# Four-byte plan rows, and six count-matrix steps set amid a group's eight tile products

## What was changed

The three rows hold four-byte integers in place of two-byte ones, and a load takes eight of them in place of sixteen. On ScalarE and TensorE each loaded value goes through one register operation (the maximum with 1) before it is used. In pass 2, from group 10 on, TensorE puts one step behind each of the first six tile products of a group, and the rest of the group's steps behind the eighth.

```diff
-LOAD_REGS = 16
+LOAD_REGS = 8
...
-        window_row, tile_row = (G[0:1, (1 + i) * (STEPS + 1):(2 + i) * (STEPS + 1)].bitcast(U16) for i in range(2))
-        done_row = G[0:1, 3 * (STEPS + 1):3 * (STEPS + 1) + WINDOWS].bitcast(U16)
+        window_row, tile_row = (G[0:1, (1 + i) * (STEPS + 1):(2 + i) * (STEPS + 1)].bitcast(I32) for i in range(2))
+        done_row = G[0:1, 3 * (STEPS + 1):3 * (STEPS + 1) + WINDOWS].bitcast(I32)
...
+            done_held = [s.alloc_register(f"done_held{j}") for j in range(LOAD_REGS)]
...
                         s.load(done_regs, done_row[:, w:w + LOAD_REGS])
-                        steps_done = [s.snap(r, min_val=1, max_val=STEPS) for r in done_regs]
+                        for held, r in zip(done_held, done_regs):
+                            s.reg_alu(held, r, 1, ALU.max)
+                        steps_done = [s.snap(r, min_val=1, max_val=STEPS) for r in done_held]
...
+            window_held = [pe.alloc_register(f"window_held{j}") for j in range(LOAD_REGS)]
...
                     pe.load(window_regs, window_row[:, i:i + LOAD_REGS])
-                    window_of[:] = [pe.snap(r, min_val=1, max_val=WINDOWS) for r in window_regs]
+                    for held, r in zip(window_held, window_regs):
+                        pe.reg_alu(held, r, 1, ALU.max)
+                    window_of[:] = [pe.snap(r, min_val=1, max_val=WINDOWS) for r in window_held]
...
                         last = mm(window_at(k, c, j), rows[:, r, :], onehot[:, r, :], start=True, stop=True)
+                        if k == 2 and c > STEP_FROM and j < LEAD:
+                            adjacency_step(steps_by(c - 1) + j)
                     last.then_inc(multiplied[h], 1)
...
-                        for i in range(steps_by(c - 1), steps_by(c)):
+                        for i in range(steps_by(c - 1) + (LEAD if c > STEP_FROM else 0), steps_by(c)):
                             adjacency_step(i)
```

## The computation

```python
def _L2_gnn_ref(x, edge_index, W_agg, W_root, b):
    def _sage_layer(x, src, dst, Wl, Wr, bias, n_nodes):
        msg_sum = jax.ops.segment_sum(x[src], dst, num_segments=n_nodes)
        cnt = jax.ops.segment_sum(jnp.ones((src.shape[0], 1), x.dtype), dst, num_segments=n_nodes)
        mean = msg_sum / jnp.maximum(cnt, 1.0)
        return mean @ Wl + x @ Wr + bias
    src, dst = (edge_index[0], edge_index[1])
    n = x.shape[0]
    for i in range(N_LAYERS - 1):
        x = _sage_layer(x, src, dst, W_agg[i], W_root[i], b[i], n)
        x = jax.nn.relu(x)
    x = _sage_layer(x, src, dst, W_agg[-1], W_root[-1], b[-1], n)
    return x
```

## Baseline

| | before |
|---|---|
| time, median of 3 (lowest to highest), us | 8583.79 (8570.0 to 8593.24) |
| the profiled execution's own time, us | 8586.09 |
| its span, us | 8584.3 |
| its mean granted TensorE clock | 0.711 |
| VectorE busy, whole span, us | 5173.0 (60%) |
| TensorE matmul busy, whole span, us | 5052.5 (59%) |
| GpSimd busy, whole span, us | 4849.7 (56%) |
| stretch 2390 to 3910 us: VectorE, TensorE, ScalarE, GpSimd busy, us | 981.20, 764.34, 657.47, 665.28 |
| the same stretch: granted clock, DMA share | 0.68, 0.37 |

### Profiler output for the unedited kernel

The page is one execution under the profiler, slowest core; times in us unless marked ns, Lnnn a source line. Parts: engine busy times, 40 slices in busy tenths (PEclk is TensorE's granted clock), DMA queues, the critical chain, the costliest instruction groups (busy, mean ns, idle before and its releaser), DMA issues.

```text
span 8584.3 us, 104266 instructions
## 1 busy us (share of the span) xinstructions
PE 5052.5 (59%) x25856; PEld 3304.9 (38%) x25856; DVE 5173.0 (60%) x17135; ACT 2007.6 (23%) x3703; POOL 4849.7 (56%) x5045
## 2 busy tenths in 40 slices
PE   5655556666444544548999987353374542673532
PEld 3444433333322222224444444253342542443532
DVE  7786567777566666662000139684477862697844
ACT  6666644444234444442000000000000000100000
POOL 6777657777544444440000037777677777677774
PEclk8777767777666666678999985676555765656765
DMA  6555557777233333336878852342123321233311
GB/s 185 157 154 156 154 163 203 201 202 201 60 120 132 129 135 136 128 142 248 291 273 297 289 181 86 112 119 56 43 80 117 117 79 37 72 107 108 114 52 33
DMA packets 728922, 1217.02 MB, mean 142 GB/s; under 512 B 109340, under 2 KB 547085, under 8 KB 714832
## 3 DMA queue, kind: packets, MB, share of 16 engines
q1 hardware_dynamic: 552716, 847.76, 29.5%
q0 software_dynamic: 161120, 311.32, 14.0%
q10 hardware_dynamic: 14688, 53.48, 1.6%
HBM read 865.31 MB, written 346.85 MB: 141 GB/s over the span
## 4 chain that ended last, share of the span: by engine, by line
POOL 47%; issue 23%; PE 19%; DVE 7%; DVEq 2%; DMA 1%; ACT 1%; SPq 0%; POOLq 0%; ACTq 0%
POOL RO L997 26%; POOL RO L967 17%; PE PS L1499 12%; PE PS L1436 3%; PE PS L1456 2%; POOL nd L980 2%; POOL at_first L973 2%; DVE bn L2049 1%; DVE cut_row L2050 1%; DVE acc L1935 1%; DVE shared L2050 1%; DVEq L2045 1%; POOL acc L1014 0%; PE PS L1346 0%; DVEq L2046 0%
## 5 line engine op out<-in xcount | busy, mean ns | idle before, releaser
L997 POOL DMA_INDIRECT RO<-table,src_t x2346 | 2244.3, 957 | 1999.7 <-DMA table<-H 1251.0
L967 POOL DMA_INDIRECT RO<-table,src_t x2346 | 2262.9, 965 | 1524.5 <-issue 725.2
L1935 DVE TENSOR_TENSOR acc<-acc,PS 128x128 f32 x3910 | 1093.5, 280 | 1078.2 <-PE PS L1539 745.8
L1539 PE MATMUL PS<-RO 128*128 128x128 f32 x3060 | 686.8, 415 | 1155.6 <-DMA RO<-table,src_t 1128.5
L1539 PEld LDWEIGHTS PS<-RO 128*128 128x128 f32 x3060 | 634.1, 316 | 1201.0 <-DMA RO<-table,src_t 1175.9
L2150 DVE TENSOR_SCALAR RO<-PS,loc_t,shared 128x128 f32<-128x128 f32 x2346 | 939.8, 402 | 0.6
L1456 PE MATMUL PS<-RO 128*128 128x128 f32 x3128 | 607.6, 374 | 395.5 <-DMA RO<-table,src_t 380.8
L1456 PEld LDWEIGHTS PS<-RO 128*128 128x128 f32 x3128 | 580.4, 284 | 484.3 <-DMA RO<-table,src_t 459.3
L2049 DVE TENSOR_SCALAR bn<-work,shared 128x128 bf16<-128x128 int16 x1567 | 409.5, 261 | 489.5 <-issue 454.8
L1436 PE MATMUL PS<-shared,bn 128*128 128x392 bf16 x784 | 293.3, 459 | 687.9 <-DVE shared L2050 415.2
L1119 ACT ACTIVATE H<-PS 128x392 f32<-128x392 f32 x784 | 392.8, 501 | 893.6 <-PE PS L1436 719.9
(11 more groups left out here) (382 smaller groups left out, 8787.0 us busy)
## 6 DMA issues: line engine op xcount, KB each, us to landing
GT<-adjacency SPq DMA_DIRECT2D x126, 1792.0 KB, 7.2
adjacency<-H SPq DMA_DIRECT2D x98, 1568.0 KB
RO<-adjacency SPq DMA_DIRECT2D x42, 1792.0 KB, 7.2
RO<-table,src_t POOLq DMA_INDIRECT x4692, 3.1
staged<-RO ACTq DMA_DIRECT2D x102, 512.0 KB
H<-staged SPq DMA_DIRECT2D x102, 512.0 KB
soft_rows<-shared SPq DMA_DIRECT2D x196, 256.0 KB
H<-soft_rows SPq DMA_DIRECT2D x98, 512.0 KB, 3.9
```

Of the source, the lines that this page charges most:

```text
L967: pool.indirect_dma_start(rows[:, h * HT + j, :], None, table[k % 2], at(src_t[:, t:t + 1]))\
L997: pool.indirect_dma_start(rows[:, g % 2 * HT + j, :], None, table[k % 2], at(src_t[:, t:t + 1]))\
L1539: last = mm(PS[:, o:o + D], block[:, j * D:(j + 1) * D], onehot[:, h * HT + j, :], start=True, stop=True)
L1935: tt(at, at, window_at(k, c, j), ALU.add).then_inc(added[h], 1 if j < n - 1 else HT - n + 1)
```

## Measured

The kernel now needs 2.3% less time.

| | before | changed |
|---|---|---|
| time, median of 4, us | 8585.96 | 8385.83 (8380.31 to 8396.91) |
| span of the profiled execution, us | 8584.3 | 8383.9 |
| first to last mask (starts), us | 2392.7 to 3906.0: 1513.3 | 2394.7 to 3703.6: 1308.9 |

The ratio is 0.9771 with a 95% interval of 0.9754 to 0.9788: 200 us faster. The forecast was 8260 us, in 8180 to 8340 us. All of the gain lies where the steps are made: that stretch is 204 us shorter.

A forecast was written before the change was run, and what follows sets the result against it. VectorE was taken to bound the steps' stretch, with its register loads as stalls. 8584 us less 362 for loads plus 40 for interleaving gave 8262, stated as 8260 us, between 8180 and 8340.

The forecast's parts named there:

- What bounds the stretch: From about 2390 to 3910 us VectorE sets the pace: busy 981 us, idle 450.5 us in 83 register-load stalls.
- What the loads give back: VectorE's 98 loads of 5.84 us become 196 of 0.6 us, 88 us exposed in all; some 362 us go.
- What the interleaving costs: Six steps amid TensorE's products delay the last by 0.9 to 1.5 us; VectorE's adds wait, 40 to 80 us in all.
- mask-bound time: Delay of TensorE's last product if VectorE's masks hold up the six steps amid the products: 0.9 us.
- GpSimd and slab stores: GpSimd's ten us of later gathers still fit a group of about 13.5 us; DMA share 0.37 leaves stores room.
- The strongest way to end slower: Traffic of three engines sets load time: 196 loads still take 5.8 us each, about 9030 us; chance of slower 0.03.

## Afterwards

### Why the prediction was wrong: the interleaving's cost was taken at a quarter of its size

**What bounds the stretch: right.** The prediction had VectorE as the pace setter, with its register loads as the largest avoidable idle time. With the four-byte rows alone, TensorE's order left as before, its stalls at loads went from 450.5 to 17.0 us. TensorE took over only a little: VectorE's wait for free mask slots went from 34.6 to 84.4 us.

**What the loads give back: right in the total.** It said that a load would take 0.6 us in place of 5.84 us, that 88 us of load time would stay exposed, and that 362 us would be saved. The loads took 0.597 us, and the four-byte rows alone took the kernel from 8587.9 to 8200.51 us, 387 us faster. The 88 us were too many, as 17.0 us were left. That the total came out close is in part luck, since 50 us more of waiting for mask slots, which the prediction did not have, stand against the 71 us that it took too many.

**What the interleaving costs: this step failed.** The prediction said that six steps amid the eight products move the last product by 0.9 to 1.5 us, that VectorE's adds wait for it, and that 88 groups cost 40 to 80 us; it took 40 us in the sum. That VectorE's adds would wait was right. The size was wrong twice over. First, 88 groups of 0.9 to 1.5 us are 79 to 132 us; the prediction gave no reason for the half that it left out. Second, the last product moved by 2.6 us and not by 0.9 to 1.5 us. Measured: 185 us (8385.83 us with both parts of the change, 8200.51 us with the rows alone).

The main cause of the outcome is this: the eight products' one signal goes up after the last of them, and with six steps in between, the products take 5.98 us from first to last in the mean in place of 3.39 us. VectorE, which in a group of the changed kernel had its sixth mask done 3.3 us after the first product's start, idles for the rest: its adds wait 250.2 us for products in the changed kernel, 31.4 us with the rows alone, 25.6 us before. Against these 219 us stand some 40 us less of waiting for free mask slots (84.4 to 44.0 us), which leaves about 180 us.

The 2.6 us per group are three things, of which the prediction counted one in full:

- The steps' own time. It took 0.25 us each, 1.5 us for six, and what the other two parts leave of the 2.6 us is 1.5 us. In one group at a granted clock of 0.50 (the 1.2 GHz level) a product and a step follow each other every 0.75 us, where with the rows alone products take 3.62 / 8 = 0.45 us at the same clock; later in that group at 1.00 (the 2.4 GHz level) every 0.39 us. The clock is not what made the products late: over all groups the mean granted clock between first and last product was 0.58 in the changed kernel and 0.55 with the rows alone.
- Waiting for a mask that is only being made. It let 0.9 us of mask-bound time be the low end, as if waiting and work overlapped; they add up. VectorE makes the group's first masks while TensorE is at its first products, so the first step stands still, for 0.57 us in the mean.
- TensorE's own register load, which the prediction had only as a saving. One comes every eight steps, and in 58 of 87 groups it falls ahead of one of the six steps amid the products. These groups take 6.23 us from first to last product, the other 29 take 5.46 us: 0.77 us for a load of 0.59 us and the register operations behind it, 0.5 us per group in the mean. With the old loads of 6.72 us in that place the order alone made the kernel 323 us slower (8911.03 us).

The block lengths, the first step's wait and the groups with and without a load are read from the trace; the 1.5 us are what is left, so the split is an estimate. The shift by position is measured: moving three steps from behind the first three products to behind the fourth to sixth took their cost from 125 to 43 us, and the first step's wait for its mask from 0.58 us per group to nothing. The part of the 82 us that this wait does not explain stays open between the register load and a higher granted clock.

**GpSimd and slab stores: right.** The prediction let GpSimd's gathers and the slab stores cost nothing. The gathers stayed off the path: GpSimd waited 634.7 us for the products before, still 386.6 us in the changed kernel, and 208.9 us with the rows alone. The DMA share rose from 0.37 to 0.43 in the stretch, and to 0.50 with the rows alone, with the time still falling.

**The strongest way to end slower did not happen.** It was that 196 loads would still take 5.8 us each. They took 0.6 us.

### What to carry to other kernels

Ask of work that is put between a producer's instructions whether the signal that the bottleneck engine waits for comes after it: filling TensorE's order cost 185 us because TensorE wasn't the limit and its last product was. Where an interleaving is wanted, put in only what is ready: three steps late in the products cost 43 us, the same three early 125 us. Keep rows that sequencers load into registers four bytes wide. A register load stands in no busy time (here 83 stalls made 450.5 us of VectorE's idle time), so look for it in the idle time put down to "issue"; and where a bracket names a semaphore, look whether a load lies in front of the instruction.

### What the runs showed of the hardware

A register load of two-byte values costs a multiple of one of four-byte values: 1.834 against 0.597 us for eight, 5.841 against 1.099 us for sixteen, on VectorE; TensorE's and ScalarE's show the same (6.746 and 6.402 us for sixteen two-byte values, 0.592 and 0.547 us for eight four-byte ones). For two-byte values sixteen in one load cost more than twice eight, with a spread from 3.583 to 6.869 us in one kernel; no run here tells why.

The Trainium skill, page DMA: Bandwidth & Descriptors, section Latency and other measured facts, gives a `tensor_load` a floor of about 600 ns. The loads of eight four-byte values look like that floor, but the trace differs: in the kernel before ScalarE's load from rank_row, of four values for all but a pass's last chunk, takes 0.308 us in the median. The measurement decides, and a load's time here follows the number of its four-byte values: on ScalarE 0.308, 0.547 and 1.020 us for four, eight and sixteen, on VectorE 0.597 and 1.099 us for eight and sixteen.

The view of that single line in the kernel before:

```profile
L1066 ACTq TENSOR_LOAD <-rank_row x65: 291/308/951, 1053.3 to 8530.6; - x65
```
